# A sandwich of mLSTM and local attention on eight cores: one statistics instruction for two tiles, joint gates, wide GpSimd instructions, norms by exp of ln, and a new order

### Which function is being tuned?

```python
def mlstm(x):                        # H=8 heads of D=64, T=256 tokens of 128
    q, k, v = x @ Wq.T, x @ Wk.T / 8, x @ Wv.T
    i, f, o = exp(x @ Wi.T + bi), exp(x @ Wf.T + bf), sigmoid(x @ Wo.T + bo)
    for t in tokens:                 # state C and n of every head
        C = f[t] * C + i[t] * outer(v[t], k[t]);  n = f[t] * n + i[t] * k[t]
        h[t] = C @ q[t] / max(abs(n @ q[t]), 1) * o[t]
    return (layernorm(h, 512) * ln_g + ln_b) @ W_out.T

def layer(x):                        # one of 2
    q, k, v = shift_token(x) @ wqkv
    q, k = rotary_xpos(l2norm(q) * qs, l2norm(k) * ks)
    x = x + softmax(mask(8 * q @ k.T, window=64)) @ v @ wo
    h = layernorm(shift_token(x)) * lg + lb
    a, g = h @ w1 + b1
    return x + (a * gelu(g)) @ w2 + b2

x = x + layernorm(mlstm(layernorm(x)))
x = x + layernorm(layer2(layer1(layernorm(x))))
```

### What does the change do?

- Statistics of a sequence: one instruction reads both tiles interleaved, so that its even and odd elements are the two tiles; the aggregation goes, except for the 512-wide head outputs.
- Gates of all 4 sequences are computed together, on 32 partitions, in place of once for each sequence. The biases are split into bfloat16 parts on 96 partitions in place of one.
- Head outputs aren't normalised before the projection. The mean is taken out of the projection's weights, and the inverse deviation is applied after it. The division by the denominator moves to GpSimd.
- The rotary products of q and k share one buffer. GpSimd adds their halves in one 1024-wide instruction and scales q and k in another.
- Inverse norms are exp(-0.5 ln(ss)) on ScalarE, in place of a power on GpSimd; q is scaled before the scores, so that the negated maximum is the bias of the softmax.
- The probabilities of all 8 heads are scaled by GpSimd, in place of even heads on VectorE and odd heads on GpSimd; VectorE takes all reciprocals.
- ScalarE's function tables are loaded ahead of the stages that need them. ln, exp and tanh don't lie in one table together.
- Semaphore increments sit on the operations, in place of a wait of the engine for itself followed by an increment. Some waits are now on a bank's evacuation.
- SLOTS and BANKS are new.

```diff
                 def stats_of(b, src):
-                    for t in range(NT):
-                        V.bn_stats(stats[b][:, t, :], src[:, t, :]).then_inc(v_step.sem, 1)
-                        v_step.next()
-                    dve.wait_ge(v_step.sem, v_step.seen)
-                    for t in range(NT):
-                        V.bn_aggr(mv[b][:, t, :], stats[b][:, t, :]).then_inc(v_step.sem, 1)
...
+                    V.bn_stats(stats[b][:, 0, :], src.rearrange("p t c -> p c t")).then_inc(stats_ready[b].sem, 1)
...
-                rotr_read = [None, None]
-
-                def rotate(b, l, t, w):
...
-                    for half in range(2):
-                        a, o = half * 32, 32 - half * 32
-                        g.tensor_tensor(r[:, w, :, a:a + 32], prod[w][:, 0, :, a:a + 32], prod[w][:, 1, :, o:o + 32],
-                                        ALU.add).then_inc(g_step.sem, 1)
...
-                def inverse_norms(b, t, w):
-                    return g.tensor_tensor(rs[b][:, t, w, :], ss[b][:, t, w, :], minus_half[:, 0:H], ALU.pow)
...
+                    g.tensor_tensor(rotr[j][:, :, :, :].rearrange("p w h (u d) -> p (w h) u d", u=2), straight_half,
+                                    crossed_half, ALU.add).then_inc(prod_read.sem, 1)
...
+                def scale_rotated(b, l, t):
...
+                    g.tensor_tensor(r, r, by, ALU.mult).then_inc(rot_ready[b].sem, 1)
+
+                def scale_probs(b, l, t):
+
+                    pool.wait_ge(inv_ready[b].sem, inv_ready[b].next())
+                    part = probs[b][t]
+                    g.tensor_tensor(part, part, rsum[b][:, t, :].unsqueeze(2).broadcast_to([P, H, P]), ALU.mult)\
+                     .then_inc(probs_ready[b].sem, 1)
...
+                def inverse_norms(b, l, t):
+                    act.wait_ge(ss_ready[b].sem, ss_ready[b].next())
+                    A.activation(rs[b][:, t, :, :], ss[b][:, t, :, :], ACT.Ln, scale=NORM_SCALE ** 2).then_inc(a_step.sem, 1)
+                    act.wait_ge(a_step.sem, a_step.next())
+                    A.activation(rs[b][:, t, :, :], rs[b][:, t, :, :], ACT.Exp, scale=-0.5).then_inc(norms_ready[b].sem, 1)
...
-                    link(V.tensor_reduce(smax[b][:, t, some], tile[:, :].rearrange("p (h t) -> p h t", h=4),
-                                         axis=AXX, op=ALU.max))
-                    V.scalar_tensor_tensor(nbias[b][:, t, some], smax[b][:, t, some], -1.0, rs[b][:, t, 0, some],
-                                           ALU.mult, ALU.mult).then_inc(max_ready[b].sem, 1)
+                    V.tensor_reduce(nbias[b][:, t, i:H:2], wait_full(use)[:, :].rearrange("p (h t) -> p h t", h=4),
+                                    axis=AXX, op=ALU.max, negate=True).then_inc(max_ready[b].sem, 1)
...
-                    part = probs[b][t][:, 0:H:2, :]
-                    V.tensor_tensor(part, part, rsum[b][:, t, 0:H:2].unsqueeze(2).broadcast_to([P, 4, P]), ALU.mult)\
-                     .then_inc(even_scaled[b].sem, 1)
...
+                def divide(b, l, t):
+                    pool.wait_ge(rden_ready[b].sem, 2 * (t + 1))
...
+                    g.tensor_tensor(o, o, rden[b][:, t, :].unsqueeze(2).broadcast_to([P, H, D]), ALU.mult)\
+                     .then_inc(hn_ready[b].sem, 1)
...
+                    for t in range(NT):
+                        ins = V.scalar_tensor_tensor(nrm[b][:, t, :], tile[:, t * C:(t + 1) * C], rstd[b][:, t:t + 1],
+                                                     out_bias[:, :], ALU.mult, ALU.add)
...
-                    link(V.tensor_tensor_scan(cum[b], bf_c.broadcast_to([H, SEQ]), tile[FG:FG + H, 0:SEQ],
+                    link(V.tensor_tensor_scan(cum, bf_c.broadcast_to([GR, SEQ]), tile[GR:2 * GR, 0:SEQ],
```

More of the change, by code:

```diff
@@ L27 @@
 EPS = 1e-5
-FG = 32
+GR = SEQS * H
 MLSTM = 0
@@ L31 @@
 TENSOR, SCALAR, VECTOR, GPSIMD, SYNC = range(5)
-GATES, LNG, LNB, LG, LB, B1, BI, BF = 0, 40, 44, 48, 50, 52, 64, 65
-COLS = 66
+GATES = 0
+LNG, LNB, LG, LB, B1, BI, BF = (SEQS * 2 * GR + at for at in (0, 4, 8, 10, 12, 24, 25))
+COLS = SEQS * 2 * GR + 26
+SPLIT = 3
+NORM_SCALE = 256.0
+BIAS_ROWS = 96
+TABLES = {
+    "exp_and_others": {"exp", "tanh"},
+    "natural_log_exp_and_others": {"exp", "ln"},
+    "gelu_and_others": {"gelu", "tanh"},
+}
+FUNCTIONS = {
+    "heads_o": {"tanh"}, "decays0": {"exp"}, "decays1": {"exp"},
+    "norms0": {"ln", "exp"}, "norms1": {"ln", "exp"},
+    "scores0": {"exp"}, "scores1": {"exp"}, "scores2": {"exp"}, "scores3": {"exp"},
+    "mlp_up0": {"gelu"}, "mlp_up1": {"gelu"}, "mlp_up2": {"gelu"},
+}
 SLOTS = {
@@ L47 @@
+        "scale_tables": (None, None, None, (  8,), None),
     },
     MLSTM: {
[L49 to L54, removed]
@@ new lines @@
+        "x_stats": (None, None, (  0,   1,   3,   5), (  1,   3,   4,   5), None),
+        "heads_k": (( 11,   2,  10,   7), None, ( 12,  13,  11,  10), None, None),
+        "x_norm": (None, None, (  2,   4,   6,   7), None, None),
+        "heads_q": (( 12,   6,  47,  33), (  8,   4,  24,  20), None, None, None),
+        "gates": ((  5,), None, (  8,), None, None),
+        "gate_bias": ((  8,), (  5,), None, None, None),
+        "mlstm_out": (None, None, ( 38,  34,  80,  73), None, (  2,   1,   8,   4)),
@@ L151, in schedule, with walk, turns, table_for @@
     return [(b, layer, name) for _, b, layer, name in sorted(order)]
-def walk(engine, stages):
-    for b, layer, name in schedule(engine):
-        stages[name](b, layer)
+def walk(engine, stages, load_table=None):
+    order = schedule(engine)
+    for i, (b, layer, name) in enumerate(order):
+        if load_table is not None:
+            load_table([later for _, _, later in order[i:]])
+        stages[name](b, layer)
+def turns(engine, *names):
+    return {(b, layer, name): i
+            for i, (b, layer, name) in enumerate(place for place in schedule(engine) if place[2] in names)}
+def table_for(later):
+    kept = dict(TABLES)
+    for name in later:
+        left = {table: has for table, has in kept.items() if FUNCTIONS.get(name, set()) <= has}
+        if not left:
+            break
+        kept = left
+    return next(iter(kept))
 def heads_of(i):
@@ L269, in block_kernel @@
         nbias = per_seq("nbias", [P, NT, H])
-        smax = per_seq("smax", [P, NT, H])
-        cum3 = sb("cum3", [P, SEQ], BF16)
-        mid_bf = sb("mid_bf", [H, SEQ], BF16)
-        bias_mid = sb("bias_mid", [1, SEQ], BF16)
-        prod = [sb(f"prod{w}", [P, 2, H, D]) for w in range(2)]
+        src_bias = sb("src_bias", [P, NT, GR])
+        cum3 = sb("cum3", [SPLIT * GR, SEQ], BF16)
+        mid_bf = sb("mid_bf", [GR, SEQ], BF16)
+        prod = [sb(f"prod{j}", [P, 2, 2, H, D]) for j in range(2)]
         sqr = [sb(f"sqr{j}", [P, 2, H, D]) for j in range(2)]
@@ L285, in block_kernel @@
         weights = [t[:, :].rearrange("p (h t) -> p h t", h=H) for t in work]
-        sums = [t[0:H, 0:3 * SEQ].rearrange("p (k t) -> p k t", k=3) for t in work]
-        cum, gi, rest = ([t[:, k, :] for t in sums] for k in range(3))
+        sums = prod[1][0:GR, :, :, :, :].rearrange("p u w h d -> p (u w h d)")[:, 0:3 * SEQ].rearrange("p (k t) -> p k t", k=3)
+        cum, gi, rest = (sums[:, k, :] for k in range(3))
         hs = [t[:, :, :].rearrange("p a t -> p (a t)").rearrange("p (t n) -> p t n", t=NT) for t in qT]
@@ L300, in block_kernel @@
         hid = [t[:, 0:3 * SEQ].rearrange("p (k t) -> p k t", k=3) for t in work]
-        gel = [t[:, :, :].rearrange("p t n -> p (t n)")[:, 0:3 * SEQ].rearrange("p (k t) -> p k t", k=3) for t in th]
+        flat_th = [t[:, :, :].rearrange("p t n -> p (t n)") for t in th]
+        gel = [t[:, 0:3 * SEQ].rearrange("p (k t) -> p k t", k=3) for t in flat_th]
+        nrm = [t[:, 3 * SEQ:4 * SEQ].rearrange("p (t c) -> p t c", t=NT) for t in flat_th]
         rsum = rden
@@ L370, in block_kernel, with place @@
         g_step = Count(sem("gpsimd_step"))
-        sq_tile = {}
         made = {}
+        products = turns(VECTOR, "query0", "query1")
+        sums_of = turns(VECTOR, "norms0", "norms1")
+        squared = turns(SCALAR, "query0", "query1")
+        rotated = turns(GPSIMD, "rotate0", "rotate1")
+        def place(of, b, l, name, t, ring):
+            turn = of[b, l, f"{name}{t}"]
+            before = [(b0, l0, n0[-1]) for (b0, l0, n0), i in of.items() if i == turn - ring]
+            return turn % ring, (before[0] if before else None)
         xv = x.rearrange("b (t p) c -> b p t c", p=P)
@@ L418, in turn_tile, with gate_products, gates_turned @@
                     full(use, to_act, last)
-                def gate_products(b, l):
-                    use = claim((b, l, "gates"))
+                def gate_products(_, l):
+                    use = claim((0, l, "gates"))
                     once.wait(gates_loaded, 16)
-                    wait_evacuated(made[b, l, "nT"])
-                    full(use, to_dve, T.matmul(use.tile[0:FG + H, 0:SEQ], gate_w, nT[b][:, :], start=True, stop=True))
```

(183 more changed lines are left out.)

370 lines of the change are left out of this document (147 added, 223 removed), and 113 rows, old and new, of the table SLOTS.

### What did one profiled run look like?

The page is one execution under the profiler, slowest core; times in us unless marked ns, Lnnn a source line. Parts: engine busy times, 40 slices in busy tenths (PEclk is TensorE's granted clock), DMA queues, the critical chain, the costliest instruction groups (busy, mean ns, idle before and its releaser), DMA issues.

```text
span 305.7 us, 6842 instructions; the slowest of 8 cores (299.9 to 305.7 us)
## 1 busy us (share of the span) xinstructions
PE 258.7 (85%) x2480; PEld 189.1 (62%) x2480; DVE 241.2 (79%) x561; ACT 187.9 (61%) x524; POOL 197.3 (65%) x240
## 2 busy tenths in 40 slices
PE   0878997987888896969898599997999997879992
PEld 0563664765345565867656486855748674879881
DVE  2794578888899999897988957888768899575486
ACT  1055842143816680869566869797967997797330
POOL 7465111031699967234899998899989999963032
PEclk9997999999779999979999989999999999799997
DMA  7970000000000000020100100200011000001002
GB/s 156 303 255 2 2 3 0 2 1 9 6 5 0 19 1 2 3 62 0 45 10 19 26 11 1 46 9 3 10 44 36 12 6 4 17 12 28 10 0 69
DMA packets 9858, 9.54 MB, mean 31 GB/s; under 512 B 5729, under 2 KB 7777, under 8 KB 9698
## 3 DMA queue, kind: packets, MB, share of 16 engines
q1 hardware_dynamic: 9538, 8.57, 10.4%
q10 hardware_dynamic: 288, 0.56, 0.7%
HBM read 5.45 MB, written 0.52 MB: 20 GB/s over the span
## 4 chain that ended last, share of the span: by engine, by line
DVE 46%; PE 30%; issue 7%; POOL 7%; ACT 7%; DMA 2%; DVEq 1%; SPq 0%; POOLq 0%
DVE prod L1191 8%; DVE stats L1040 4%; PE bank L623 4%; ACT work L964 3%; DVE ss L1194 3%; PE bank L546 3%; PE bank L536 3%; DVE smax L1212 3%; PE bank L611 3%; DVE nrm L1053 3%; PE bank L612 3%; PE bank L440 2%; DVE qT L1163 2%; POOL rotr L824 2%; DMA th<-bias_rows_in 2%
## 5 line engine op out<-in xcount | busy, mean ns | idle before, releaser
L964 ACT ACTIVATE work<-bank,nbias,rs 128x128 f32<-128x128 f32 x128 | 57.2, 474 | 11.3 <-DVE nbias L1214 11.3
L831 POOL TENSOR_TENSOR rs<-ss,minus_half 128x8 f32<-128x8 f32 x32 | 53.9, 1684 | 2.9 <-POOL rotr L824 2.1
L800 POOL TENSOR_SCALAR veps<-mv 128x2 f32<-128x2 f32 x28 | 6.1, 218 | 71.9 <-DVEq L1047 71.7
L824 POOL TENSOR_TENSOR rotr<-prod 128x256 f32<-128x256 f32 x64 | 45.5, 732 | 7.1 <-DVEq L1199 2.8
L546 PE MATMUL bank<-wqkv_sb,sT 128*128 128x512 f32 x96 | 47.5, 622 | 1.0 <-ACT sT L932 0.5
L1191 DVE TENSOR_TENSOR prod<-bank,rot 128x1024 f32<-128x1024 f32 x32 | 39.1, 1221 | 6.7 <-DVE prod L1191 3.2
L964 ACT ACTIVATION_READ_ACCUMULATOR work<-bank,nbias,rs 128x1 f32 x128 | 28.3, 221 | 0.0
L546 PEld LDWEIGHTS bank<-wqkv_sb,sT 128*128 128x128 f32 x96 | 17.4, 197 | 16.8 <-issue 13.1
L947 ACT ACTIVATE sqr<-bank 128x512 f32<-128x512 f32 x32 | 18.8, 611 | 8.9 <-PE bank L546 7.9
L1212 DVE TENSOR_REDUCE smax<-bank 128x4 f32<-128x512 f32 x32 | 21.9, 684 | 1.3 <-DVE mv L1044 0.4
L801 POOL TENSOR_TENSOR rstd<-veps,minus_half 128x2 f32<-128x2 f32 x28 | 20.6, 735 | 2.3
(11 more groups left out here) (144 smaller groups left out, 664.3 us busy)
## 6 DMA issues: line engine op xcount, KB each, us to landing
work<-v SPq DMA_DIRECT2D x16, 128.0 KB, 2.3
wqkv_sb<-wqkv_in SPq DMA_DIRECT2D x1, 1536.0 KB, 12.7
stream<-stream SPq DMA_DIRECT2D x16, 56.0 KB, 2.0
work<-w_in SPq DMA_DIRECT2D x1, 682.0 KB, 8.8
x_in<-x SPq DMA_DIRECT2D x4, 128.0 KB, 8.3
mw<-mlstm_w_in ACTq DMA_DIRECT2D x1, 512.0 KB, 6.7
mw<-mlstm_w_in SPq DMA_DIRECT2D x1, 512.0 KB, 8.0
wo_sb<-wo_in SPq DMA_DIRECT2D x1, 512.0 KB, 12.8
```

The source lines that it names most:

```text
L824: g.tensor_tensor(r[:, w, :, a:a + 32], prod[w][:, 0, :, a:a + 32], prod[w][:, 1, :, o:o + 32], ALU.add).then_inc(g_step.sem, 1)
L831: return g.tensor_tensor(rs[b][:, t, w, :], ss[b][:, t, w, :], minus_half[:, 0:H], ALU.pow)
L964: ins = A.activation(probs[b][t][:, h, :], use.tile[:, j * P:(j + 1) * P], ACT.Exp, scale=rs[b][:, t, 0, h:h + 1], bias=nbias[b][:, t, h:h ...
```

### What were the times without the change?

| | |
|---|---|
| time, median of 3 runs | 308.16 us (307.98 to 309.22) |
| span of the profiled execution, slowest core | 305.7 us |
| spans of the 8 cores | 299.9 to 305.7 us |
| TensorE (PE) busy | 258.7 us, 85% of the span |
| VectorE (DVE) busy | 241.2 us, 79% |
| ScalarE (ACT) busy | 187.9 us, 61% |
| GpSimd (POOL) busy | 197.3 us, 65% |
| chain of waits, share of the span | DVE 46%, PE 30%, issue 7%, POOL 7%, ACT 7% |

### What happened to the run time?

Faster: a run takes 7.6% less time than it did.

The kernel after the change takes 284.69 us (median of 4 runs, 283.68 to 284.77), the one before 308.07 us in the same comparison: a ratio of 0.924 (95% interval 0.921 to 0.927), 23.4 us faster. The profiled execution took 283.68 us, its span is 281.4 us.

The account below looks back on a forecast made before the run. TensorE was taken to bound the kernel, with only its 47 us idle time to win: 3 us at the start, 10 in the middle and 1 in the tail, 14 us in all, so 308.16 becomes 294 us, range 282 to 304 us.

Parts of the forecast that it names:

- What bounds the kernel: Whole kernel: TensorE, busy 258.66 us of 305.7 us; only its 47 us of idle time can be won.
- The engines' loads: Whole kernel: VectorE 241 to roughly 185 us, GpSimd 197 to roughly 155 us, ScalarE an estimated 12 us more on 188.
- the idle time of the middle: Middle, where VectorE and GpSimd are over 80% busy and hold back transposes and banks: 10 us of TensorE's idle time won.
- The start: First 20 us, where VectorE splits biases and builds gates on few partitions: 3 us won of about 11 us idle.
- The tail: End of the kernel: 1 us of TensorE's idle time won.
- TensorE's own work: Whole kernel: TensorE's own work, 258.66 us busy, hardly changes.
- The rival: Each tile's chain: 1024-wide GpSimd scaling and norms behind ScalarE's logarithm lengthen it, ending at 312 us; slower by over 0.5%: 0.09.

### Why was the prediction right in direction and range, and short in size?

The forecast was 14 us won and 294 us, with a range of 282 to 304 us. Measured were 23.4 us and 284.69 us: faster as forecast, inside the range and near its lower end.

**The main cause.** The kernel became faster because VectorE stopped holding TensorE back. With VectorE's statistics by tile, its scaling of the even heads and the multiplication of the maximum taken out of the kernel before, and nothing else, the time fell to 0.950 of before (0.944 to 0.956). With the same three put back into the kernel after, and nothing else, it rose from 0.924 to 1.009. The first of these kernels leaves the scaling out, where the change moves it to GpSimd, so 0.950 is the most that this part gives in the old order. Both edits change the length of a tile's chain as well as VectorE's load, and the runs don't part the two. One statistics instruction for two tiles alone, which is a real part of the change, gave 0.966 (0.952 to 0.981).

GpSimd's powers are not so simple. Replaced by multiplications in the kernel before, they gave nothing (1.005). Put back into the kernel after, they cost more than the whole gain (1.071), and with VectorE's load put back too it was 1.061. In these two kernels both powers of a tile, 3.25 us, stand between the rotation of q and k and their scaling, and TensorE waits for that. The kernel before had one of them there, 1.65 us, and the other behind it. So the runs don't tell what the new order is worth under the old load. With the loads gone in both, the new order is better than the old one, 0.924 to 0.945 (0.937 to 0.953), and the parts that no run isolated are in this difference too.

**What bounds the kernel** was forecast rightly: TensorE, with its idle time as the main thing to win. It went from 47.0 to 27.1 us.

**The engines' loads** were nearly right for two of three. VectorE was forecast at 185 us and came to 189.2; GpSimd at 155 and 147.8, with the 1024-wide scaling at 1.9 us against an estimated 2. ScalarE was forecast 12 us up and came 2.7 us down. The two small instructions a tile (7.1 us) and five more table loads (6.4 us) did come, but its softmax lost the per-partition scale, which had not been counted, and with it 11.4 us, as the rows of the last section show.

**The term that was mis-sized is the idle time of the middle.** The prediction took back 10 us, because it called TensorE nearly full in the second half and most of the relief off the path. Between the first 20 us and the last 21.4 us TensorE was idle for 29.6 us and is for 6.9: 22.8 us came back (29.61 less 6.86), over twice the term. The stretch that was read, 220 to 260 us, had only 3.2 us idle and stood for the half that was full. Another 20.9 us lay between 20 and 180 us. The five longest rows of TensorE's waits all named VectorE, with about 16 us behind the first 20 us. The reason given for the 10 us was half right. VectorE did hold TensorE back. GpSimd, which was called over 80% busy in the middle together with VectorE, was so only from 140 us on (35.3 to 36.8 us of each 40); between 20 and 260 us it was busy for 68%, and lighter powers alone won nothing (1.005).

**The start was forecast 3 us shorter and became longer.** The bias and gate work on few partitions did shrink: VectorE is busy for 4.5 in place of 12.1 us of the first 20. But TensorE's first matmul starts at 11.37 us, where it started at 8.60 us, and its idle time there grew by 1.6 us. In the trace VectorE's list has the statistics of the second sequence ahead of the normalisation of the first. The inverse deviation of the first was ready at 5.29 us, and VectorE stood for 6.08 us until 10.29 us for the second sequence's load. No run tried the other order.

**The tail** was forecast 1 us shorter. TensorE's idle time in the last 21.4 us was 6.1 us and is 7.2 us, so nothing was won there.

**TensorE's own work** was held to be constant. Its busy time fell by 4.3 us, with a mean granted clock of 0.985 on the profiled core in place of 0.960, while its matmuls are the same in number but for two (2480 and 2482). The two groups of the mLSTM's projections alone make 3.7 of it, 458 to 417 ns and 655 to 618 ns an instruction at the same shapes. With the 6.0 us more idle time won than forecast, this is the 10.3 us by which the span fell further than 14 us.

**The rival** was that the wide GpSimd instructions and the norms behind the logarithm lengthen each tile's chain. They didn't set the time: GpSimd has 3% of the chain of waits, ScalarE 1%. But the danger was real in another form. Between the rotation and the scaling of a tile the new order has no slack for GpSimd: with two powers (3.25 us a tile) put back there the ratio was 1.071, and TensorE waited 23.1 us for rotated tiles.

### What carries over to other kernels?

An engine that is not the busiest can set the time: read which engine the busiest one waits for in every stage, not only in the fullest, and take work off that engine first. What is removed need not pay by its size: 10.9 us less of statistics gave 3.4% and 22.1 us less of scaling and small multiplications 2.1%, though the intervals overlap, so that the shorter chain is worth more is a guess here. Where an instruction stands can count as much as its length: in the old order, with one power of 1.65 us between rotation and scaling, the powers cost nothing that could be measured, and in the new one, with both of them there, more than the whole gain. Measure an order against the same load at the same places before giving it the credit.

### What did the runs show of the hardware?

**A small VectorE instruction waited out a wide GpSimd one.** In the kernel after, the maximum over 16 sums of squares takes 770 ns on average and 174 to 2307 ns, and before it took 352 ns on average. VectorE's and GpSimd's timelines at one place (start, length, what):

```profile
232.08 1.97 DVE L1268 TENSOR_SCALAR ss<-ss 128x16 f32<-128x16 f32 x1
```

```profile
231.67 2.35 POOL L910 TENSOR_TENSOR rotr<-prod 128x1024 f32<-128x1024 f32 x1
```

GpSimd's instruction ends at 234.02 us, VectorE's at 234.05 us: the small one is held until the wide one has ended. It is no single case. Of the 16 instructions of the group ten took over 0.3 us, and each of the ten ended 0.02 to 0.04 us behind a 1024-wide GpSimd instruction. The Trainium skill, page "GPSIMD Engine Reference", section "1. Specifications", says that the engine shares its SBUF interfaces with VectorE, and that this contends with VectorE's instructions in a 2-port perf mode or with two SBUF inputs. The trace agrees as far as the wait goes; in which mode the instruction ran no run shows. The group takes 12.3 us in place of 5.6 us.

**The scale operand of the softmax cost some 90 ns an instruction.** ScalarE's groups, before and after:

```profile
L964 ACT ACTIVATE work<-bank,nbias,rs 128x128 f32<-128x128 f32 x128 | 57.2, 474 | 11.3 <-DVE nbias L1214 11.3
```

```profile
L1046 ACT ACTIVATE work<-bank,nbias 128x128 f32<-128x128 f32 x128 | 45.8, 399 | 1.6 <-DVE nbias L1273 1.4
...
L1076 ACT ACT_TABLE_LOAD x14 | 18.0, 1283 | 0.3
```

In the runs with the old order, where the softmax has both operands, it took 473 to 487 ns, and in those with the new order, with the bias alone, 376 to 399 ns. From start to start it is 0.44 us a head in a run of them at 188 us before, and 0.34 us at 196 us after. The Trainium skill, page "ScalarE: Activation LUTs", section "What ACT_TABLE_LOAD costs", gives about 93 ns for each such operand; the runs agree, with 74 to 111 ns. On the 128 instructions of a core the groups differ by 11.4 us, more than the five added table loads cost (15 in place of 10, 1283 ns each).

**A table load cost its own 1.28 us and little more.** Pieces of the chain of the kernel before:

```profile
186.37 0.60 ACT sqr L947
186.99 1.28 ACT L964
188.28 3.56 ACT work L964 x16
```

The load starts 0.02 us behind the instruction ahead of it and the softmax 0.01 us behind the load. The Trainium skill, page "ScalarE: Activation LUTs", section "What ACT_TABLE_LOAD costs", counts about 1283 ns for the load, which agrees, and about 2.66 us for a switch with its drain; this place shows 1.31 us, and here the trace decides.

**GpSimd's power is dear for its size.** In the kernel before it took 1684 ns on 128x8 elements, where the multiplication in its place took 208 to 260 ns in the runs that had it, and the power on 128x4 and 128x2 elements took 1043 and 735 ns.
